# Layer 0's table in two passes, the gathered half first, with the first indices loaded ahead of the flags

**Profiler page.** One profiled execution on the slowest core, in us unless ns is written; L12 is line 12 of the kernel. 1 busy time (PEld: TensorE's weight loads), 2 busy tenths in 40 slices (PEclk: granted clock), 3 DMA queues, 4 the chain that ended last, 5 costly groups with the idle time before them and its releaser, 6 DMA issues.

```text
span 8117.6 us, 248401 instructions
## 1 busy us (share of the span) xinstructions
PE 5900.3 (73%) x46756; PEld 4529.4 (56%) x46757; DVE 5636.7 (69%) x13486; ACT 3854.1 (47%) x10073; POOL 5839.0 (72%) x6169
## 2 busy tenths in 40 slices
PE   6778788778778777887546666666666666666667
PEld 5555566555555555565435555555555555555556
DVE  5555555555555555555658888888888888888887
ACT  4444444444444444444334545454454544545453
POOL 4777777777777777777577777777777777777760
PEclk8999999989999999999778889898898988988897
DMA  4222222222222222222211111112112111111110
GB/s 112 41 41 41 41 41 41 42 41 42 41 42 41 42 42 41 41 41 41 37 32 31 32 32 31 32 31 32 31 32 32 31 32 31 32 31 32 32 27 17
DMA packets 298880, 305.92 MB, mean 38 GB/s; under 512 B 192681, under 2 KB 196375, under 8 KB 297929
## 3 DMA queue, kind: packets, MB, share of 16 engines
q0 software_dynamic: 196896, 260.30, 18.0%
q1 hardware_dynamic: 99476, 38.71, 2.1%
q10 hardware_dynamic: 2068, 3.20, 0.1%
HBM read 285.45 MB, written 16.30 MB: 37 GB/s over the span
## 4 chain that ended last, share of the span: by engine, by line
POOL 40%; issue 24%; PE 16%; SPq 8%; DVE 4%; POOLq 3%; ACT 2%; DVEq 2%; DMA 1%; ACTq 0%
POOL big L508 40%; SPq L384 5%; PE pu L1113 3%; POOLq L496 2%; PE ps L995 2%; PE pu L1009 2%; ACT ST L1233 2%; SPq L380 2%; PE pu L1043 2%; PE ps L1032 2%; PE ps L1027 2%; SPq L382 1%; DMA big<-q_dram,idx 1%; PE pu L1039 1%; DVE state L842 1%
## 5 line engine op out<-in xcount | busy, mean ns | idle before, releaser
L508 POOL DMA_INDIRECT big<-q_dram,idx x3077 | 2905.9, 944 | 1030.8 <-issue 1024.7
L508 POOL DMA_INDIRECT big<-x_dram,idx x3076 | 2920.2, 949 | 970.4 <-issue 966.2
L1113 PE MATMUL pu<-Y,S 128*128 128x265 f32 x7856 | 2293.7, 440 | 1076.6 <-DVE state L842 1073.2
L1113 PEld LDWEIGHTS pu<-Y,S 128*128 128x128 f32 x7856 | 1587.3, 213 | 1436.3 <-issue 1156.4
L813 DVE TENSOR_TENSOR Y<-big,ps 128x1040 f32<-128x1040 f32 x982 | 1211.6, 1234 | 368.6 <-PE pu L1113 246.0
L612 DVE TENSOR_TENSOR S<-ps,few 128x1024 f32 x976 | 1195.3, 1225 | 158.0 <-DVE few L607 121.1
L652 DVE TENSOR_TENSOR ps<-ps,rowX 128x512 f32<-128x512 f32 x490 | 342.9, 700 | 1304.6 <-ACT rowX L1244 1300.6
L1233 ACT COPY ST<-ps 128x1024 bf16<-128x1024 bf16 x488 | 493.9, 1012 | 1257.9 <-PE ps L995 1242.5
L1009 PE MATMUL pu<-rowX,S 128*128 128x192 bf16 x3928 | 553.3, 267 | 429.0 <-SPq L406 383.3
L1316 ACT COPY ST<-ps 128x1024 bf16<-128x1024 bf16 x489 | 494.5, 1011 | 608.9 <-PE ps L1136 561.3
L1027 PE MATMUL ps<-big,identb 128*128 x2928 | 537.6, 294 | 244.4 <-ACT ST L1233 239.0
(11 more groups left out here) (180 smaller groups left out, 8261.7 us busy)
## 6 DMA issues: line engine op xcount, KB each, us to landing
big<-x_dram SPq DMA_DIRECT2D x6272, 0.3 KB
big<-q_dram SPq DMA_DIRECT2D x6144, 0.4 KB
big<-q_dram,idx POOLq DMA_INDIRECT x3077
big<-x_dram,idx POOLq DMA_INDIRECT x3076
rowX<-flag_dram SPq DMA_DIRECT2D x196, 32.0 KB
x_dram<-big SPq DMA_DIRECT2D x7, 483.0 KB, 6.7
idx<-srcT_dram SPq DMA_DIRECT2D x98, 32.0 KB
dstc<-dstT_dram SPq DMA_DIRECT2D x98, 32.0 KB
```

The costliest lines, as they stand in the source:

```text
L508: nc.gpsimd.indirect_dma_start(o, None, x_dram if l else q_dram, bass.IndirectOffsetOnAxis(ap=idx[:, half, t:t + 1], axis=0)).then_inc(gat ...
L1113: last = t_.matmul(bank, Sf[:, t, :], Y[:, t, :], start=(t == 0), stop=(t == 7))
```

**Starting point.**

| what | value |
| --- | --- |
| time, median of 3 runs | 8103.56 us (8102.66 to 8106.47) |
| span of the profiled execution (its own time) | 8117.6 us |
| PE / PE weight loads busy | 5900.3 us (73%) / 4529.4 us (56%) |
| DVE busy | 5636.7 us (69%) |
| ACT busy | 3854.1 us (47%) |
| POOL busy | 5839.0 us (72%) |
| chain that ended last | POOL 40%, issue 24%, PE 16%, SP's queue 8% |
| granted TensorE clock, mean | 0.895 |

**Computes.**

```python
def _L0_gnn_ref(x, edge_index, W1, b1, W2, b2):
    src = edge_index[0]
    dst = edge_index[1]
    x_i = x[dst]
    x_j = x[src]
    msg_in = jnp.concatenate([x_i, x_j - x_i], axis=-1)
    h = jax.nn.leaky_relu(msg_in @ W1 + b1, NEG_SLOPE)
    h = jax.nn.leaky_relu(h @ W2 + b2, NEG_SLOPE)
    return jax.ops.segment_sum(h, dst, num_segments=x.shape[0])

# _L1_gnn_ref: an attention layer of 4 heads over the same edges
x = _layernorm(x + _L0_gnn_ref(x, edge_index, ...), axis=-1)
x = _layernorm(x + _L1_gnn_ref(x, edge_index, ...), axis=-1)
```

**Patch.** The loop over the table's 25 groups becomes one over 50: the first 25 make the source half, the next 25 the destination half, with transposes and their copies done in both. Matmuls, copies and differences are 64 columns a block wide instead of 128. The two scratch buffers move from `big` into `S`, whose clearing moves to the end of the setup. The index work moves to earlier groups, the weights block to group 27, the flags to group 33. SyncE writes the index tables between the table's chunks, loads the first two supersteps' indices right behind, and only then reads the destinations for the flags.

```diff
@@ -156,9 +156,9 @@
         srcT = big[:, 2 * NC * P:2 * NC * P + T].bitcast(i32)
         dstT = big[:, 2 * NC * P + T:2 * NC * P + 2 * T]
         ln_t = [big[:, c * BC * D:(c + 1) * BC * D].rearrange("p (b d) -> p b d", d=D) for c in range(2)]
-        spare = 2 * NC * P + 2 * T
-        stT = [big[0:D + 1, spare + 4 * P * k:spare + 4 * P * (k + 1)] for k in range(2)]
-        res = [big[:, spare + 4 * P * k:spare + 4 * P * (k + 1)] for k in range(2, 4)]
+        Sx = S[:, :, :].rearrange("p t n -> p (t n)").bitcast(f32)
+        stT = [Sx[0:D + 1, 4 * P * k:4 * P * (k + 1)] for k in range(2)]
+        res = [Sx[:, 8 * P + 4 * D * k:8 * P + 4 * D * (k + 1)] for k in range(2)]
         xT = [rowA[:, 0:BC // 2 * P], rowX[:, 0:BC // 2 * P]]
         o2 = [Yf[:, k * 512:(k + 1) * 512] for k in range(4)]
@@ -246,6 +246,15 @@
         o_out = sem("o_out")
         block = ctx.enter_context(nc.Block())
+        def four(ap, n):
+            return ap[:, 0:n * D].rearrange("p (b d) -> p b d", d=D)
+        def table_part(k, j):
+            a = k % FOURS * 4
+            n = min(4, NB - a)
+            return pq[:, 1 - k // FOURS, a:a + n, j, :], n
         def supers(eng, body, rolled=NS // 2 * 2):
@@ -332,27 +341,6 @@
                              pq[:, 1, QCUT[k]:QCUT[k + 1], :, :].rearrange("p b k d -> p b (k d)")
                              ).then_inc(s["q_out"], 16)
-            q_chunk(0)
-            q_chunk(1)
-            sp.wait_ge(s["rc"], NU)
-            sp.dma_start(srcT_dram[:, :], srcT).then_inc(s["t_out"], 16)
-            q_chunk(2)
-            sp.wait_ge(s["b2"], 1)
-            sp.dma_start(b2q[:, :], b2p[0:1, :, :]).then_inc(s["b2in"], 16)
-            sp.wait_ge(s["rc"], 2 * NU)
-            sp.dma_start(dstT_dram[:, :], dstT).then_inc(s["t_out"], 16)
-            q_chunk(3)
-            sp.wait_ge(s["t_out"], 32)
-
-            at = dst.rearrange("(p c) -> p c", p=P)
-            whole = edges.bitcast(i32)
-            sp.dma_start(whole[:, 1:FLAGS + 1], at).then_inc(s["flag_in"], 16)
-            sp.wait_ge(s["pad"], 1)
-            with nc.allow_non_contiguous_dma(reason="one destination per row"):
-                sp.dma_start(whole[1:P, 0:1], at[0:P - 1, FLAGS - 1:FLAGS]).then_inc(s["flag_in"], 16)
-            sp.dma_start(flag_dram[E:EP].rearrange("(a c) -> a c", a=2),
-                         rowD[0:2, 0:(EP - E) // 2].bitcast(f32)).then_inc(s["flag_out"], 16)
-
             def chunk(l, i, half):
                 sp.wait_ge(gdone, i + (l * NS + 1))
@@ -409,9 +397,30 @@
                         row_numbers(0, i + 1, 1 - half) if more > 1 else None
                 sp.sem_inc(gdone, 1)
+            q_chunk(0)
+            sp.wait_ge(s["rc"], NU)
+            sp.dma_start(srcT_dram[:, :], srcT).then_inc(s["t_out"], 16)
+            q_chunk(1)
+            sp.wait_ge(s["rc"], 2 * NU)
+            sp.dma_start(dstT_dram[:, :], dstT).then_inc(s["t_out"], 16)
+            q_chunk(2)
+            q_chunk(3)
+            sp.wait_ge(s["t_out"], 32)
             for i in range(2):
-                chunk(0, i, i)
+                sp.dma_start(idx[:, i, :], srcT_dram[:, i * TS:(i + 1) * TS]).then_inc(idx_in[i], 16)
+                sp.dma_start(dstc[:, i, :], dstT_dram[:, i * TS:(i + 1) * TS]).then_inc(dst_in[i], 16)
                 row_numbers(0, i, i)
+            at = dst.rearrange("(p c) -> p c", p=P)
+            whole = edges.bitcast(i32)
+            sp.dma_start(whole[:, 1:FLAGS + 1], at).then_inc(s["flag_in"], 16)
+            with nc.allow_non_contiguous_dma(reason="one destination per row"):
+                sp.dma_start(whole[1:P, 0:1], at[0:P - 1, FLAGS - 1:FLAGS]).then_inc(s["flag_in"], 16)
+            sp.wait_ge(s["b2"], 1)
+            sp.dma_start(b2q[:, :], b2p[0:1, :, :]).then_inc(s["b2in"], 16)
+            sp.wait_ge(s["pad"], 1)
+            sp.dma_start(flag_dram[E:EP].rearrange("(a c) -> a c", a=32),
+                         rowD[0:32, 0:(EP - E) // 32].bitcast(f32)).then_inc(s["flag_out"], 16)
             sp.wait_ge(s["flag"], 1)
             sp.dma_start(flag_dram[0:E].rearrange("(p c) -> p c", p=P), edges[:, 0:FLAGS]).then_inc(s["flag_out"], 16)
             sp.wait_ge(s["q_out"], 16 * (len(QCUT) - 1))
@@ -533,7 +542,6 @@
             for k in range(2):
                 link(v.memset(stT[k][D:D + 1, :], 1.0))
             link(v.memset(va2[:, :], 0.0))
-            link(v.memset(S[:, :, :], 0.0))
             link(v.memset(srcT[:, NT:T], 0))
             link(v.memset(dstT[:, NT:T], float(PADNODE)))
@@ -576,28 +584,36 @@
                 link(v.tensor_copy(b2p[:, 1, :], b2r[:, 1, :]))
                 v.tensor_tensor(b2p[:, 2, :], b2r[:, 1, :], b2p[:, 1, :], ALU.subtract).then_inc(s["b2"], 1)
...
+            def flags():
+                whole = edges.bitcast(i32)
+                dve.wait_ge(s["t_out"], 32)
+                link(v.memset(whole[0:1, 0:1], -1))
+                dve.wait_ge(s["flag_in"], 32)
+                link(v.tensor_tensor(edges[:, 0:FLAGS], whole[:, 1:FLAGS + 1], whole[:, 0:FLAGS], ALU.not_equal))
+                v.tensor_scalar(edges[:, 0:FLAGS], edges[:, 0:FLAGS], -BIG, None, ALU.mult).then_inc(s["flag"], 1)
+            for k in range(2 * FOURS + 1):
+                if k < 2 * FOURS:
+                    part, n = table_part(k, 0)
                     dve.wait_ge(tab0["p0"], k + 1)
                     if k >= 2:
                         dve.wait_ge(tab0["v"], k - 1)
...
+                    v.tensor_tensor(four(res[k % 2], n), four(ps[5 + k % 2 * 2], n), part, ALU.subtract
+                                    ).then_inc(tab0["r"], 1)
                 if k:
...
+                    mid, n = table_part(k - 1, 1)
+                    low, n = table_part(k - 1, 2)
                     dve.wait_ge(tab0["p1"], k)
...
+                    v.tensor_tensor(low, four(res[(k - 1) % 2], n), mid, ALU.subtract).then_inc(tab0["v"], 1)
+                if k == 3:
                     rows(0)
                 if k == 12:
+                    rows(1)
+                if k == FOURS + 2:
                     weights()
...
+                if k == FOURS + 8:
+                    flags()
             def hv(ap, h):
                 return ap[:, h * 4:(h + 1) * 4, :]
@@ -669,14 +685,8 @@
             link(v.memset(rowX[:, :], 0.0))
             dve.wait_ge(s["b2in"], 16)
             link(v.memset(Y[:, :, :], 0.0))
+            link(v.memset(S[:, :, :], 0.0))
             dve.sem_inc(clean, 1)
-
-            whole = edges.bitcast(i32)
-            dve.wait_ge(s["t_out"], 32)
-            link(v.memset(whole[0:1, 0:1], -1))
-            dve.wait_ge(s["flag_in"], 32)
-            link(v.tensor_tensor(edges[:, 0:FLAGS], whole[:, 1:FLAGS + 1], whole[:, 0:FLAGS], ALU.not_equal))
-            v.tensor_scalar(edges[:, 0:FLAGS], edges[:, 0:FLAGS], -BIG, None, ALU.mult).then_inc(s["flag"], 1)
             supers(dve, steps0)
             tails(dve, 0, turn0(0))
             dve.wait_ge(L[0]["acc"], STEPS + PAST)
@@ -960,30 +970,34 @@
                                         ident[0:n, 0:n])
                 last.then_inc(s["rt"], 1)
...
+            for k in range(2 * FOURS + 1):
+                if k < 2 * FOURS:
+                    b0 = k % FOURS * 4
+                    if k < FOURS and b0 in XCUT:
+                        pe.wait_ge(x_in[XCUT.index(b0)], 32 if XCUT.index(b0) == 2 else 16)
                     if k >= 2:
                         pe.wait_ge(tab0["tc"], k - 1)
...
+                    for b in range(b0, min(b0 + 4, NB)):
                         last = t_.transpose(ps[4 + k % 2 * 2][0:D, b % 4 * P:b % 4 * P + P], x0[:, b, :], ident[:, :])
                     last.then_inc(tab0["tp"], 1)
                 if k:
                     a = k - 1
+                    b0 = a % FOURS * 4
+                    half = 1 - a // FOURS
                     if a == 0:
                         pe.wait_ge(w1_ok, 1)
                     pe.wait_ge(tab0["tc"], k)
                     if a >= 2:
                         pe.wait_ge(tab0["r"], a - 1)
...
+                    for b in range(b0, min(b0 + 4, NB)):
+                        last = t_.matmul(ps[5 + a % 2 * 2][:, b % 4 * D:b % 4 * D + D],
+                                         stT[a % 2][:, b % 4 * P:b % 4 * P + P], w1[:, half * D:half * D + D],
+                                         start=True, stop=True)
                     last.then_inc(tab0["m"], 1)
...
+                    if 5 <= a < 5 + NU:
+                        index_rows(0, a - 5)
+                    if 14 <= a < 14 + NU:
+                        index_rows(1, a - 14)
             pe.wait_ge(s["bt"], 2)
             def transposes(k, buf):
@@ -1197,34 +1211,29 @@
                 a_.copy((srcT, dstT)[k][:, q * 4 * P:q * 4 * P + n], ps[(k * NU + q) % 2][:, 0:n]
                         ).then_inc(s["rc"], 1)
...
+            for k in range(2 * FOURS + 2):
+                if k < 2 * FOURS:
+                    n = min(4, NB - k % FOURS * 4)
```

(62 more changed lines are left out.)

**Outcome.** The kernel now needs 0.86% more time.

The changed kernel is slower: 8175.53 us, the median of 4 runs (8169.8 to 8182.0), against 8103.64 us (8102.66 to 8106.47), a ratio of 1.0086 with a 95% interval of 1.0073 to 1.0098. The forecast was 8090 us.

What follows compares the result with a forecast made beforehand. The prediction took gather issue to pace both layers. From 8103.6 us it took off 17 for an earlier first gather and added 4 for VectorE's work under gathers: near 8090.5, given as 8090 us, range 8079 to 8102.

Steps and rivals of the forecast that it cites:

- gathers pace both layers at 1.25 us each: Both layers: about 6,150 gathers at 1.25 us make 7,690 of 8,104 us; the first gather's start moves the end almost one for one.
- the forecast of what lets the first gather start: Before layer 0: last table chunks and destination table land, then the gather near 78 us instead of 95.1, a gain of 17.
- Its strongest way to the slow side: Table's first pass: TensorE stays at slow matmuls, the pass ends at 85 us, VectorE takes 8 us from gathers, giving 8110.
- the first pass ends near 70 us: Table setup: the pass making the gathered half was to end near 70 us rather than 80.
- 10 us off for half-width work and the weights block: Table's first pass: the weights block (3.8 us of PE wait) and half-width work go, ending it near 70 us, not 80.
- the flags' transfers held the first indices: SyncE's queue before layer 0: last table chunk leaves at 80.96 us, flag traffic keeps the queue until 91.35, then indices come.
- 3 to 5 us would be lost to VectorE's work under early gathers: Early layer 0 gathers: flag operations (3.4 and 1.8 us) and the second pass's small ones cost 3 to 5 us.
- the second pass would cost nothing behind two buffered supersteps: Table's second pass, about 45 us: layer 0's compute starts near 130 us, free if 160 us of buffered gathers cover it.

**Why the prediction was wrong.**

The change made the kernel 0.86% slower (8175.53 us against 8103.64) where a gain of 13 us was forecast. The main cause is a wait that the prediction did not see. GpSimd may fill a group's buffer only when the semaphore z1, which TensorE raises, has its opening count, and TensorE gives that count behind its whole table loop in program order. In one pass this cost nothing: TensorE's table work ended at 78.4 us, ahead of the last chunk (80.96 us). In two passes it stood behind the second pass too, which no gather reads, and GpSimd's first gather came at 153.35 us instead of 95.12. With only this release moved ahead of the table, the first gather came at 100.66 us and the kernel took 8127.31 us instead of 8175.53.

Point by point:

- That gathers pace both layers at 1.25 us each, so that the start moves the end one for one, was right: the first gather moved by 58.2 us and the last by 58.2 us. In part this evenness is chance, as layer 0 was 1.5 us shorter than before and what follows it 1.4 us longer.
- The step that failed is the forecast of what lets the first gather start. The prediction counted the last chunk, both index tables and the indices, and put the gather at 78 us. It left out the release. Its strongest way to the slow side, 8110 us, had only a slow TensorE and VectorE's interference in it. Of the 75.4 us between 78 and 153.35, 52.7 went with the release alone, another 19.7 when the matmuls were 128 columns wide as well, and 3.0 stayed.
- That the first pass ends near 70 us was wrong as well: TensorE's last matmuls of that pass run from 89.21 to 90.2 us, and SyncE's last chunk leaves near 94. The prediction took 10 us off for half-width work and the weights block; eight matmul instructions of half width took 1.60 us against 1.70. With them TensorE stayed slow through both passes, while in the kernel before it was fast from 47 to 53 us and from 67.8 us to the end of the table. The prediction named a slow TensorE as its way to the slow side, but with the pass ending at 85 us. With matmuls of 128 columns TensorE turned fast at 36.9 us, the first gather came 20.8 us earlier and the kernel took 8153.46 us. With the release moved and matmuls of 128 columns together the first gather came at 80.96 us and the kernel took 8106.0 us, even with the kernel before (ratio 0.9992, interval 0.9983 to 1.0002). So the estimate of 78 us fits a kernel with both properties, and this one has neither. The Trainium skill, page "TensorE: Matmul & The Clock Gate", Part 1, says that a monitor sets the clock by how busy TensorE has been recently, 1.2 GHz or 2.4 GHz. The traces agree on two paces a factor of two apart (0.85 and 0.44 us for four transposes). Busy time as the profile gives it does not tell them apart: from 47 to 67 us PE reads 20.00 us of 20 in the changed kernel, at the slow pace, and 19.48 with matmuls of 128 columns, at the fast one.
- That the flags' transfers held the first indices was right: in the kernel before, with the order of these loads alone changed, the first gather came 5.5 us earlier. The kernel then took 8102.75 us, too close to the kernel before to call (ratio 0.9994, interval 0.9984 to 1.0004).
- That 3 to 5 us would be lost to VectorE's work under early gathers was right in size where gathers did start early: layer 0's gathers, first to last, took 3845.9 us with the release moved against 3842.6 in the kernel before, 3.3 us more. In the changed kernel, whose gathers start after that work, they took 3841.2 us. There the term does not apply. The Trainium skill, page "GPSIMD Engine Reference", section 1, has GpSimd's SBUF interface shared with VectorE, with contention for instructions in a 2-port mode or with two SBUF inputs. The traces agree for the long operations: 4.62 us for a gather under the two flag operations, the first of which has two SBUF inputs, and 0.94 under a memset. Short operations with two SBUF inputs (0.41 to 0.68 us) left the gathers over them between 0.94 and 1.19 us.
- That the second pass would cost nothing behind two buffered supersteps was right as to the edge work: with the release moved it began at 169.30 us, and the last gather of layer 0 was still 47.9 us earlier. But the pass took 62.7 us (89.96 to 152.65 us) where about 45 was forecast, and it was not free, since the release hung on it.

What stays open: the medians of the result differ by 71.9 us, the first gathers by 58.2. The stretch behind the last gather took 235.5 us in the kernel before, 239.9 in the changed one and 221.6 to 238.0 in the other four traces, in no order that the edits explain. Part of the last 14 us is sampling: the four runs of the kernel before lie between 8102.7 and 8106.5 us, a later 25 runs of it between 8101.1 and 8119.4 with a median of 8110.26, and against that median the changed kernel is 65.3 us longer. The two traced executions, each the slowest of its kernel, are 62.6 us apart, of which 4.4 lie behind the last gather. The rest is not settled. It is also not shown why TensorE stays slow with half-width matmuls. The run with 128 columns also changed how the results are read from PSUM. As the kernel before, with 128 columns and other reads, turned fast too, the width is the likelier of the two.

**What to carry to other kernels.**

When work is split so that a consumer can start on the first part, list every wait of the consumer, also those that are met only by bookkeeping: an opening count or a release that stands behind the whole loop in the producer's program moves with the loop's end. Moving it ahead gave 48 us here, for one semaphore's count. And halving a matmul's columns need not halve its time. Here, with fresh weights for each matmul, it saved 0.10 us of 1.70 at the slow pace, and TensorE never came to the fast one.

**What the runs showed of the hardware that was not expected.**

Eight fp32 matmul instructions with 128 weight columns took 1.60 us with 64 moving columns and 1.70 us with 128, at the slow pace. With the narrower ones TensorE, busy 130.5 us of 140 by the profile, never reached the fast pace, and the granted clock read 1.00 throughout. A gather stretched from 0.94 to 4.62, 4.69 and 5.27 us under two back-to-back VectorE operations on 3125 columns, a sum of 5.2 us. The longest is from the kernel with the release moved and 128 columns:

```profile
92.26 3.42 DVE L596 TENSOR_TENSOR big<-big 128x3125 f32<-128x3125 int32 x1
92.34 5.27 POOL L520 DMA_INDIRECT big<-q_dram,idx  x1 [0.30 <-issue]
95.71 1.79 DVE L597 TENSOR_SCALAR big<-big 128x3125 f32<-128x3125 f32 x1
```

In the three, and in the kernel before, where it took 2.76 us, the gather began under the first operation and ended 0.1 us after the second. Memsets of up to 2.19 us under gathers did not lengthen them.
